# The second layer's two chains three quarters of a layer apart, the feed-forward half added on VectorE, and the entry in a new order

**Profiler page.** One profiled execution on the slowest core, in us unless ns is written; L12 is line 12 of the kernel. 1 busy time (PEld: TensorE's weight loads), 2 busy tenths in 40 slices (PEclk: granted clock), 3 DMA queues, 4 the chain that ended last, 5 costly groups with the idle time before them and its releaser, 6 DMA issues.

```text
span 1842.0 us, 26732 instructions
## 1 busy us (share of the span) xinstructions
PE 1803.3 (98%) x9518; PEld 1405.9 (76%) x9518; DVE 1337.7 (73%) x1841; ACT 1168.5 (63%) x2414; POOL 768.0 (42%) x692
## 2 busy tenths in 40 slices
PE   6999999999999999999999999999999999999997
PEld 5788887777777777787777777777777777777653
DVE  6476447697869776977697768777877787778654
ACT  3353447677667766867586768676867676666442
POOL 4611233455235624553364346434643363323222
PEclk9999999999999999999999999999999999999998
DMA  4244542344244423442343244333533443233001
GB/s 140 69 123 123 147 134 92 126 132 143 69 132 132 143 75 121 154 121 86 115 155 115 87 126 150 108 102 116 166 95 101 126 156 97 92 115 114 29 1 46
DMA packets 172645, 206.02 MB, mean 112 GB/s; under 512 B 11617, under 2 KB 116449, under 8 KB 172386
## 3 DMA queue, kind: packets, MB, share of 16 engines
q1 hardware_dynamic: 172514, 204.32, 35.3%
HBM read 200.35 MB, written 3.93 MB: 111 GB/s over the span
## 4 chain that ended last, share of the span: by engine, by line
PE 94%; DVE 3%; issue 1%; ACT 1%; DMA 0%; SPq 0%; POOL 0%; DVEq 0%; POOLq 0%; ACTq 0%
PE PS L1363 25%; PE PS L1373 18%; PE PS L1419 18%; PE PS L1406 10%; PE PS L1334 8%; PE PS L1345 4%; PE PS L1384 3%; PE PS L1508 2%; PE PS L1394 1%; DVE acc L1032 1%; PE PS L1430 1%; PE PS L1525 1%; DMA xb_raw<-up_wT_in 0%; PE PS L1536 0%; PE PS L1530 0%
## 5 line engine op out<-in xcount | busy, mean ns | idle before, releaser
L1032 DVE SCALAR_TENSOR_TENSOR acc<-PS,par_all,acc 128x510 f32<-128x510 f32 (+2 forms) x480 | 356.0, 742 | 193.8 <-ACT acc L665 189.5
L685 ACT ACTIVATE E<-csb,bias_t 128x256 f32<-128x256 f32 (+1 forms) x1024 | 381.2, 449 | 83.8 <-PE PS L1406 82.1
L352 POOL TENSOR_TENSOR wo_lo<-wo_raw,wo_hi 128x512 fp32r<-128x512 f32 x128 | 165.2, 1291 | 482.8 <-ACT wo_hi L709 482.8
L1047 DVE TENSOR_TENSOR E<-E,cbm 128x768 f32<-128x768 f32 x256 | 293.7, 1158 | 0.0
L1363 PE MATMUL PS<-xn_hi,wx_hi 128*128 128x512 f32 x640 | 266.3, 416 | 3.5 <-DVE acc L1032 3.5
L1363 PE MATMUL PS<-xn_lo,wx_hi 128*128 128x512 f32 x640 | 251.4, 393 | 0.0
L1363 PE MATMUL PS<-xn_hi,wx_lo 128*128 128x512 f32 x640 | 250.5, 391 | 0.0
L370 POOL TENSOR_TENSOR sqsum<-sqsum,sq 128x512 f32<-128x512 f32 x112 | 150.8, 1346 | 184.3 <-ACT sq L704 184.3
L1373 PE MATMUL PS<-xn_hi,wg_hi 128*128 128x512 f32 x512 | 210.1, 410 | 0.0
L1419 PE MATMUL PS<-wo_hi,yn_hi 128*128 128x512 f32 x512 | 202.6, 396 | 0.8 <-DVE yn_lo L1066 0.8
L1373 PE MATMUL PS<-xn_hi,wg_lo 128*128 128x512 f32 x512 | 200.3, 391 | 0.0
(11 more groups left out here) (179 smaller groups left out, 3345.8 us busy)
## 6 DMA issues: line engine op xcount, KB each, us to landing
csb<-cs_rows SPq DMA_DIRECT2D x128, 768.0 KB, 5.1
wo_raw<-out_wT_in SPq DMA_DIRECT2D x128, 256.0 KB, 2.7
wx_raw<-in_wT_in SPq DMA_DIRECT2D x80, 256.0 KB, 2.9
wg_raw<-in_wT_in SPq DMA_DIRECT2D x64, 256.0 KB, 2.9
xb_raw<-gate_wT_in SPq DMA_DIRECT2D x28, 256.0 KB, 3.0
xb_raw<-up_wT_in SPq DMA_DIRECT2D x28, 256.0 KB, 3.3
dw_raw<-down_wT_in SPq DMA_DIRECT2D x28, 256.0 KB, 2.7
out<-total SPq DMA_DIRECT2D x8, 256.0 KB, 2.1
```

What stands on the lines that cost most here:

```text
L352: nc.gpsimd.tensor_tensor(lo, value, hi.bitcast(F32), ALU.subtract).then_inc(done, 1)
L685: a = nc.scalar.activation(E[:, c % 2, b, h, ROWS[s]], csb[:, c % 2, h, b, ROWS[s]], ACT.Exp, bias=bias_t[:, 4 * (d % 2) + 2 * b + s, GH * ...
L1032: nc.vector.scalar_tensor_tensor(out=dst, in0=by_batch(PS[:, BX, :])[:, :, 0:SEQ - k], scalar=tap_par(d, t, 3 - k), in1=dst, op0=ALU.mult, ...
L1047: nc.vector.tensor_tensor(E[:, c % 2, b], E[:, c % 2, b], m, ALU.mult).then_inc(S["sc_done"], 1)
```

**Starting point.**

| | before |
|---|---|
| median of 3 runs | 1845.01 us (1840.41 to 1846.41) |
| profiled execution, its own time | 1843.79 us |
| its span in the trace | 1842.0 us |
| TensorE busy | 1803.3 us, 98% |
| VectorE busy | 1337.7 us, 73% |
| ScalarE busy | 1168.5 us, 63% |
| GpSimd busy | 768.0 us, 42% |
| mean granted clock of TensorE | 0.994 |

**Computes.**

```python
x = L0_attn_hidden_states
xn = _layernorm(x)
x = x + _L0_attn_ref(xn, ...) + _L0_ffn_ref(xn, ...)
xn = _layernorm(x)
x = x + _L1_attn_ref(xn, ...) + _L1_ffn_ref(xn, W, mask)

# _L1_attn_ref
h = jnp.einsum('blv,dv->bld', xn, Win) + bin            # 512 -> 64
def body(h, p):                                         # four times, in order
    y = jax.nn.silu(layernorm(h, l1w, l1b))
    y = sconv(y, pr + 1j * pi, lr + 1j * li)            # a decaying rotation along the sequence
    h = h + y * scl
    y = layernorm(h, l2w, l2b)
    y = jax.nn.silu(jnp.einsum('bld,fd->blf', y, w1) + b1_)
    y = jnp.einsum('blf,df->bld', y, w2) + b2_
    return (h + y, None)
h = layernorm(h, lnl_w, lnl_b)
return jnp.einsum('bld,vd->blv', h, Wout) + bout        # 64 -> 512

# _L1_ffn_ref
return jnp.einsum('bsh,oh->bso', xn, W * mask)
```

**Modification.**

- The loop of layer 1 goes by layers. Chain 1 does its scan half after the feed-forward half of chain 0, so that it stands three quarters of a layer behind. Each engine gets its own new order.
- `down_l1` now starts its PSUM sum anew (`start=f == 0`). `add_hidden`, new on VectorE, adds that sum and the bias to `hcs`, and ScalarE squares the result from SBUF. `carry` stays ahead of the scan half alone.
- At the entry, the products with `cmat` go ahead of the last products of layer 0, those with `w1_all` behind the first variance; the bias product goes to bank LIN instead of an `up` bank; `center_columns`, the statistics and the second normalization of the tiles move; the first linear tile is finished before the loop.
- The four outputs of chain 0 share bank 7 and go out one by one between the steps of chain 1's last half layer.

```diff
-OUT_BANKS = [7, 1, 7, 1, 2, 3, 4, 5]
+OUT_BANKS = [7, 7, 7, 7, 2, 3, 4, 5]
...
@@ GpSimd
+            for l in range(DEPTH):
+                if l > 0:
+                    add_bias(2 * l - 1)
+                    power(1, 2 * l - 1)
+                power(0, 2 * l + 1)
+                if l == 0:
+                    add_bias(0)
+                power(1, 2 * l)
+                if l > 0:
+                    add_bias(2 * l)
+                power(0, 2 * l + 2)
+            power(1, 2 * DEPTH - 1)
             power(1, 2 * DEPTH)
+            add_bias(TT - 1)
...
@@ ScalarE
             def square_l1(x, n):
-                act.wait_ge(C[x]["hc_done"], n + 1)
                 h = PS[:, ACC[x], 0:SEQ]
...
+                if n == 0:
+                    act.wait_ge(C[x]["hc_done"], 1)
+                    nc.scalar.activation(hsq[:, x, :], h, ACT.Square, bias=cbias[:, 0:1]).then_inc(C[x]["sqr_done"], 1)
+                    nc.scalar.activation(hcs[:, x, :], h, ACT.Identity, bias=cbias[:, 0:1]).then_inc(C[x]["hcs_done"], 1)
+                elif n % 2 == 1:
+                    act.wait_ge(C[x]["hc_done"], n + 1)
                     nc.scalar.activation(hsq[:, x, :], h, ACT.Square).then_inc(C[x]["sqr_done"], 1)
                     nc.scalar.activation(hcs[:, x, :], h, ACT.Copy).then_inc(C[x]["hcs_done"], 1)
+                else:
+                    act.wait_ge(C[x]["hcs_done"], n + 1)
+                    nc.scalar.activation(hsq[:, x, :], hcs[:, x, :], ACT.Square).then_inc(C[x]["sqr_done"], 1)
...
-            act.wait_ge(S["b1_mm"], 1)
-            for l in range(DEPTH):
-                nc.scalar.activation(w1_all[:, l, :], w1_all[:, l, :], ACT.Copy, scale=lpar_all[:, l, 7:8]).then_inc(S["scaled"], 1)
             act.wait_ge(S["b1_added"], 1)
             square_l1(0, 0)
             for l in range(DEPTH):
                 nc.scalar.activation(csc[:, l, :], cmat[:], ACT.Copy, scale=lhalf[:, l, 6:7]).then_inc(S["scaled"], 1)
+            act.wait_ge(S["bt_mm"], 1)
+            nc.scalar.activation(bias_o[:], PS[:, LIN, :], ACT.Copy).then_inc(S["bt_ready"], 1)
+            half_silu(0, 0)
             copy_xn2T(4)
             copy_xn2T(5)
-            half_silu(0, 0)
             copy_xn2T(6)
             copy_xn2T(7)
...
+            act.wait_ge(S["b1_mm"], 2)
+            for l in range(DEPTH):
+                nc.scalar.activation(w1_all[:, l, :], w1_all[:, l, :], ACT.Copy, scale=lpar_all[:, l, 7:8]).then_inc(S["scaled"], 1)
+            for l in range(DEPTH):
+                if l > 0:
+                    half_silu(0, l)
+                    square_l1(1, 2 * l - 1)
+                square_l1(0, 2 * l + 1)
+                if l > 0:
+                    hidden_act(1, l - 1)
+                square_l1(1, 2 * l)
+                if l == 0:
+                    act.wait_ge(S["b1_ready"], 1)
+                hidden_act(0, l)
+                half_silu(1, l)
+                square_l1(0, 2 * l + 2)
+                if l == 0:
+                    nc.scalar.activation(wout[:], wout[:], ACT.Copy, scale=blp[:, 1:2]).then_inc(S["bt_ready"], 1)
...
@@ VectorE
                         tile_statistics(2 * q - 9)
+                        if q == 6:
+                            statistics(0, 4)
                     elif last and q == 7:
-                        statistics(0, 4)
                         dve.wait_ge(S["lin_loaded"], 32)
                         mask_linear(0)
                         dve.wait_ge(S["w_loaded"], 80)
                         nc.vector.tensor_tensor(cmat[:], ident[:], cmat[:], ALU.subtract).then_inc(S["cmat_ready"], 1)
                     elif last and q == 8:
                         mask_linear(2)
+                        center_columns()
                     elif last and q == 9:
-                        for j in range(4):
-                            normalize2(j)
+                        normalize2(0)
+                        normalize2(1)
...
+            def add_hidden(x, l):
+                dve.wait_ge(C[x]["hc_done"], 2 * l + 3)
+                nc.vector.scalar_tensor_tensor(out=hcs[:, x, :], in0=PS[:, ACC[x], 0:SEQ], scalar=cbias[:, l + 1:l + 2], in1=hcs[:, x, :], op0=ALU.add, op1=ALU.add).then_inc(C[x]["hcs_done"], 1)
...
-            center_columns()
+            normalize2(2)
+            normalize2(3)
             y_sum(e, CT - 1)
             gated(e, CT - 1)
             low_y(e, CT - 1)
+            dve.wait_ge(S["b1_mm"], 1)
+            nc.vector.tensor_scalar(cbias[:], PS[:, VAR, 16:17 + DEPTH], 0.0, None, ALU.add).then_inc(S["b1_added"], 1)
             mean_square(e)
-            for j in range(3):
+            for j in range(2):
                 add_out(1, e, j)
                 dve.wait_ge(S["o_added"], 4 * e + j + 1)
                 tile_statistics(4 + j)
-                if j == 1:
-                    statistics(4, 6)
+            statistics(4, 6)
+            var_eps(0, 0)
+            add_out(1, e, 2)
+            normalize2(4)
+            normalize2(5)
+            dve.wait_ge(S["o_added"], 4 * e + 3)
+            tile_statistics(6)
+            normed(0, 0)
+            add_out(1, e, 3)
+            dve.wait_ge(S["o_added"], 4 * e + 4)
+            tile_statistics(7)
+            statistics(6, 8)
             dve.wait_ge(S["b1_mm"], 2)
             dve.wait_ge(S["half_ready"], 1)
-            nc.vector.tensor_scalar(cbias[:], PS[:, VAR, 16:17 + DEPTH], 0.0, None, ALU.add).then_inc(S["b1_added"], 1)
             nc.vector.tensor_tensor(b1p[:, 0, :].rearrange("p (l f) -> p l f", l=DEPTH), PS[:, VAR, 8:8 + 2 * DEPTH].rearrange("p (l f) -> p l f", l=DEPTH),
                                     lpar_all[:, :, 10:12], ALU.add).then_inc(S["b1_added"], 1)
             dve.wait_ge(S["b1_added"], 2)
             nc.vector.tensor_scalar(b1p[:, 1, :], b1p[:, 0, :], 0.5, None, ALU.mult).then_inc(S["b1_ready"], 1)
...
+            for l in range(DEPTH):
+                if l > 0:
+                    add_linear(2 * l - 1)
+                phase_z(0, l)
+                if l == 0:
+                    normalize2(6)
+                    normalize2(7)
+                else:
+                    var_eps(1, 2 * l - 1)
+                phase_scan(0, l, 0)
+                phase_scan(0, l, 1)
+                phase_rows(0, l)
+                if l == 0:
+                    add_linear(0)
+                else:
+                    normed(1, 2 * l - 1)
+                    hidden(1, l - 1, 0)
+                var_eps(0, 2 * l + 1)
+                if l > 0:
+                    hidden(1, l - 1, 1)
+                normed(0, 2 * l + 1)
+                if l > 0:
+                    add_hidden(1, l - 1)
+                    add_linear(2 * l)
+                var_eps(1, 2 * l)
+                hidden(0, l, 0)
+                hidden(0, l, 1)
+                normed(1, 2 * l)
+                add_hidden(0, l)
+                phase_z(1, l)
+                var_eps(0, 2 * l + 2)
+                phase_scan(1, l, 0)
+                phase_scan(1, l, 1)
+                normed(0, 2 * l + 2)
+                phase_rows(1, l)
+            add_output(0, 1)
             var_eps(1, 2 * DEPTH - 1)
+            add_output(1, 2)
+            normed(1, 2 * DEPTH - 1)
+            add_output(2, 3)
+            hidden(1, DEPTH - 1, 0)
+            add_output(3, 4)
+            hidden(1, DEPTH - 1, 1)
+            add_hidden(1, DEPTH - 1)
+            var_eps(1, 2 * DEPTH)
             add_linear(TT - 1)
...
             normed(1, 2 * DEPTH)
...
@@ TensorE
                         a = mm(PS[64 * r:64 * r + 64, ACC[x], 0:SEQ], w2_all[:, 2 * l + f, :], ffh[:, x, f, r * SEQ:(r + 1) * SEQ],
-                               start=False, stop=f == 1, skip_group_check=True)
+                               start=f == 0, stop=f == 1, skip_group_check=True)
...
-                    if i in (2, 3):
-                        pe.wait_ge(S["out_ready"], i - 1)
+                    if 1 <= i <= 3:
+                        pe.wait_ge(S["out_ready"], i)
...
             pe.wait_ge(S["cmat_ready"], 1)
...
             mm(PS[:, VAR, 16:17], cmat[:], blp[:, 0:1], start=True, stop=True, skip_group_check=True)
             for l in range(DEPTH):
                 a = mm(PS[:, VAR, 17 + l:18 + l], cmat[:], lpar_all[:, l, 9:10], start=True, stop=True, skip_group_check=True)
             a.then_inc(S["b1_mm"], 1)
+            out_product(e, CT - 1, range(2))
+            pe.wait_ge(S["b1_added"], 1)
+            square_sums(e, last=True)
+            out_product(e, CT - 1, range(2, 4))
             pe.wait_ge(S["cen_step"], 3)
             for blk in range(2):
                 pe.wait_ge(S["ln2T_copied"], 4)
                 enter(0, 0, blk)
                 a = enter(0, 1, blk)
             a.then_inc(C[0]["hc_done"], 1)
-            pe.wait_ge(S["b1_added"], 2)
+            pe.wait_ge(S["o_added"], 4 * e + 2)
+            pe.wait_ge(S["trig_loaded"], 32)
+            pe.wait_ge(S["w_loaded"], 80)
```

(110 more changed lines are left out.)

**Effect.**

| | before | changed |
|---|---|---|
| median, us | 1843.38 (11 runs, 1840.41 to 1846.41) | 1852.93 (11 runs, 1848.44 to 1859.90) |
| span of the profiled execution, us | 1842.0 | 1850.9 |
| TensorE busy, us | 1803.3 | 1803.3 |
| VectorE busy, us | 1337.7 | 1347.3 |
| GpSimd busy, us | 768.0 | 771.9 |

A forecast was written before the change was run, and what follows sets the result against it. TensorE was taken as nearly the bound, with latency and order holding the time. Entry about 1 us earlier, first to last `phase` 7.0 us more and ending 5.1 us less net 0.9 us more: 1845.5 us, range 1837 to 1853.

The forecast's parts named there:

- The sum of the prediction: Whole kernel: first `phase` about 1 us earlier, first to last `phase` 7.0 us more, ending 5.1 us less; net 0.9 us more.
- TensorE is nearly the bound: Full layer of both chains, old kernel: 22.15 us, TensorE busy for 20.30; without two carries about 19.2 us.
- latency and order would hold the time: Layer: one chain needs 8.9 us from square to `phase` product, an estimated 18 us per layer without any wait.
- separate rounds of variance, power and spread open gaps: Layer: four powers, 1.00 us each, no longer in pairs; each variance, power and spread leaves its own TensorE gap.
- the epsilon comes late behind a hidden product on VectorE: Layer, VectorE: epsilon of chain 0 is reached only behind chain 1's first hidden half; no separate size given.
- a normalization stands between the scans and their rotation: Layer, VectorE: chain 0's last normalization stands between chain 1's scans and their rotation; no separate size given.
- The failed step in the layer: Loop of layer 1: walking the new order with old durations gives about 22.6 us per layer instead of 22.15.
- The failed step in the entry: Entry: the first `phase` starts about 1 us earlier, with one more linear part done.
- The ending: Last `phase` to end: about 21 instead of 26.1 us, from outputs in gaps and a shorter last feed-forward half.
- the stretch to chain 1's first scan half: From the first `phase` until chain 1 has done its first scan half: 15.7 us, then three layers of 22.6.
- The strongest slower case: New VectorE and ScalarE order costs another 1.5 us in each of four layers, 1852 us; slower by over 0.3%: chance 0.20.

**Why the prediction was wrong.**

The change set the chains three quarters of a layer apart, let VectorE add the feed-forward half, and laid out the entry anew. The forecast was 1845.5 us, no measurable difference; measured were 1852.93 us against 1843.38 us. That lies just inside the stated range of 1837 to 1853 us, but it is a clear loss of 9.5 us where none was forecast. (The sum of the prediction, 0.9 us more, on the 1845.01 us then known makes 1845.9 us and not 1845.5; the 0.4 us do not matter.)

**The main cause.** The new order made every full layer longer, 23.57 instead of 22.15 us, although TensorE had 1.07 us less to do in it. Three full layers are 4.3 of the 8.9 us by which the profiled executions differ. The wider spacing put the last `phase` another 6.0 us later, and the shorter ending gave 4.3 us of it back, 1.7 us net. The entry is the other 2.9 us. Whole kernels divide it much alike: with the new entry but the old order the kernel took 1847.16 us, 4.1 us above the kernel before; 5.4 to 5.8 us more came with the order of the layers, VectorE's addition and the ending. VectorE's addition alone, in the old order, left the time where it was (1843.89 us). So by the medians the order is the larger part and the entry the smaller. The 9.5 us are not a lower clock of some runs: at the same mean granted clock of 0.994 the changed kernel took 1851.6 to 1854.4 us and the kernel before 1842.2 to 1843.8 us.

**What bounds the stage.** The prediction said that TensorE is nearly the bound but that latency and order would hold the time, and that was right. Two carries (the products that copy `h` back into PSUM) went from each layer, 1.07 us of TensorE's work. In the old order none of it came back: a layer grew by 0.6 us when VectorE added the half in their place. In the new order it did help, since with the carries put back a layer took 24.33 us, 0.76 us more; so the order without VectorE's addition would have cost still more. The prediction was also right that separate rounds of variance, power and spread open gaps: TensorE was idle for 4.3 us of a layer instead of 1.9 us, and 3.6 us of that it waited for GpSimd's powers, for which it had not waited before. Its claim that the epsilon comes late behind a hidden product on VectorE was tested: with the epsilon ahead a layer fell by 0.94 us. Its claim that a normalization stands between the scans and their rotation is in the trace, where VectorE sat idle for 1.08 us ahead of that normalization; it was not tried by itself.

**The failed step in the layer: forecast at 22.6 us, measured at 23.57.** This term of the sum was too small by 1.0 us, three times. The forecast took every duration from the old trace, and they did not hold in the new order. A hidden product issued during GpSimd's bias add took 1.38 instead of 0.69 us; with that add cut to one column the layer fell by 0.71 us, as the product did by 0.69 us. A power that starts just behind the start of a scan took 1.4 instead of 1.01 us, twice per layer; that part was not tried by itself. The Trainium skill, page "SBUF — State Buffer", section "Who interferes with whom", states that a VectorE instruction with two inputs in SBUF contends with a GpSimd instruction that reads SBUF, and that the order of issue decides who blocks. The bias add agrees with it. A hidden product issued 0.10 us behind a power (1.01 us) shows no such hold-up: it kept its 0.69 us, and both ran side by side; there the measurement decides.

**The failed step in the entry: forecast 1 us earlier, it came 2.9 us later.** This is the largest single miss of the sum, 3.9 us, and the prediction gave no working for it. VectorE's centering of the columns, 2.1 us, now stood ahead of the last heads: TensorE was busy for 2.52 of 5 us where it had been busy for 4.84, and in the next 5 us it was granted 0.50 of its clock, 1.2 GHz, where it had kept 2.4 GHz. With the centering back at its old place the clock stayed at 2.4 GHz there, and the first scan half of chain 0 reached TensorE 5.4 us earlier. The size is less firm than the mechanism. In five more traces with the new entry TensorE was busy for 2.4 to 3.2 us of the same 5 us and a stretch at half clock followed each time, but the first `phase` started anywhere from 1737.9 to 1742.3 us (1742.3 in the changed kernel); in the two traces with the old entry it started at 1735.9 and 1739.3 us.

**The ending, forecast 5.1 us shorter, was 4.3 us shorter**, and the stretch to chain 1's first scan half took 16.1 us instead of the forecast 15.7. Both were near. That the ending was near is in part luck: from the end of the last `phase` the mean granted clock was 0.80 in the kernel before and 0.92 in the changed one, and the forecast had no clock in it.

**What the sum had left out: the clock.** Three kernels that mended a part of the loss, by 0.7 or 0.9 us per layer or up to 5.4 us in the entry, took 1852.67, 1856.3 and 1855.18 us, none clearly less than the changed one. In their last 26 to 29 us the mean granted clock was 0.72, 0.68 and 0.63, against 0.92 in the changed kernel. With products added that only keep TensorE busy in its waits, the second of them fell from 1856.3 to 1847.19 us, with a clock of 1.00 in the ending. Among the 11 runs of the changed kernel the one with the highest mean clock, 0.997, had a span of 1846.4 us, and the one with the lowest, 0.989, 1858.1 us. The page "TensorE: Matmul & The Clock Gate" of the Trainium skill, section "What's actually happening", says that the throttled state is the default and activity releases it; the added products agree with it.

The strongest slower case that the prediction named was 1.5 us more in each of four layers, 1852 us in all. The time fits, but in part by luck: beyond the forecast layer the measured one cost 1.0 us in each of three, and more than that came from the entry, which the case did not hold. It was given too small a chance.

**Open.** Why the clock fell further in the ending of those three kernels than in the profiled execution of the changed one is not settled. How the 9.5 us divide is known only to the width of the intervals, 2.0 to 5.5 us for the entry alone; the trace of the new entry with the old order does not show where its 4.1 us arise, since its first `phase` started at 1737.9 us, 1.4 us earlier than before. Six of ten runs of that kernel had a mean clock of 0.991 or 0.992, and the kernel before had 0.994 or more, so the clock may carry much of it; that was not tried.

**What to carry to other kernels.**

Before taking durations from an old trace into a new order, look at which VectorE instructions with two SBUF inputs would now run beside which GpSimd adds, since the old trace shows no hold-up that its order happened to avoid. Here rounds over several engines were cheap in pairs with other products between them and dear one by one. Look at the clock too, also in a stretch that the change only rearranges. Where TensorE is busy some 80% of a stretch, compare the granted clock of all variants before believing that a shorter path is a faster kernel.

**What the runs showed of the hardware.**

- A VectorE product of 128x512 from SBUF, 0.69 us alone, took 1.38 and 1.64 us when issued during a GpSimd add of 1.27 and 1.38 us; a GpSimd power of 128x4 took 1.42 instead of 1.01 us when started 0.14 us behind a scan, and 1.01 us with a VectorE product started 0.10 us after it.
- In the full layers TensorE kept its full clock at 19.23 us busy of 23.57. In the ending of the kernel that took the epsilon ahead of the hidden product the mean granted clock was 0.69, and 1.00 with added products there and in the layers; the time fell by 9.1 us.
- At the entry TensorE was busy for 2.52 of 5 us, with no wait over 1.17 us, and in the next 5 us it was granted half its clock.
- With 0.94 us taken from each layer, and a lower clock in the ending, the median was 1856.3 us against 1852.93 us.
